# Two ways to turn the tokens of x: four transposes on the matrix engine, or block loads and one block transpose on VectorE

### What does this kernel compute?

```python
# x: (64, 64, 256), cat: (64,), W: (32, 256, 256), We: (8, 256, 256)
h = einsum('bti,bio->bto', x, W[cat]) + b[cat][:, None, :]
logits = einsum('btd,ed->bte', h, gate_w)
top_val, top_idx = top_k(logits, 2)
top_w = softmax(top_val)
y_all = einsum('btd,edm->btem', h, We)
ffn = sum(take_along_axis(y_all, top_idx) * top_w)
out = x + ffn
```

### What was edited?

x is loaded a second time, by four DMAs for each group. Each takes 32 of the feature columns out of every 128 into 32 partitions. A partition then holds tokens 32 apart, in runs of 32 floats (128 bytes). `nc.vector.transpose` transposes each block of 32 by 32 within its partitions, and the result is x with the features on partitions, as `cond` needs it. The transposes on PE, their PSUM tile and the copies on ACT are gone. The plain loads of x stay, since the sum begins with x, but their place in SP's order is later at the start. The ring of blocks holds three groups.

```diff
+XBRING = 3
+Q = 32
...
+        x_blk = sb("x_blk", [P, XBRING, K, G * P // Q, Q])
+        x_turn = sb("x_turn", [P, K, G, P])
...
+            def load_x_blocks(g):
+                rows = x_t[g * G:(g + 1) * G].rearrange("n (c j) (k a i) -> a j k (n c) i", j=Q, k=K, i=Q)
+                for a in range(P // Q):
+                    sp.dma_start(x_blk[a * Q:(a + 1) * Q, g % XBRING], rows[a]).then_inc(xblk_in[g % XBRING], 16)
...
-            load_x(0)
+            load_x_blocks(0)
             sp.wait_ge(cats_in, 16)
             load_w(0)
             load_we(0)
             load_we(1)
-            load_x(2)
+            load_x_blocks(1)
             load_we(2)
-            load_x(3)
             load_we(3)
+            load_x(0)
             load_we(4)
             load_w(1)
-            for u in range(2 * G, 4 * G):
-                load_x(u)
+            load_x(1)
+            load_x_blocks(2)
             load_w(2)
-            for u in range(4 * G, XRING):
+            for u in range(2, XRING):
                 load_x(u)
             for u in range(TILES):
                 if u % G == 0 and u // G + WRING < GROUPS:
 
                     sp.wait_ge(conded, u // G + 1)
                     load_w(u // G + WRING)
+                if u % G == 0 and u // G + XBRING < GROUPS:
+                    sp.wait_ge(xturn_ok, u // G + 1)
+                    load_x_blocks(u // G + XBRING)
                 sp.wait_ge(added, (u + 1) * E)
                 sp.dma_start(out_t[u], acc[:, u % RING, 1, :]).then_inc(stored[u % RING], 16)
...
-            def x_copy(g):
-                act.wait_ge(turned, g + 1)
-                if g >= 1:
-                    act.wait_ge(conded, g)
-                nc.scalar.activation(x_turn[:], ps_turn[:], ACT.Copy).then_inc(xturn_ok, 1)
...
+            def x_blocks(g):
+                dve.wait_ge(xblk_in[g % XBRING], (g // XBRING + 1) * 16 * P // Q)
+                if g >= 1:
+                    dve.wait_ge(conded, g)
+
+                nc.vector.transpose(x_turn[:].rearrange("p k g t -> p (k g t)"),
+                                    x_blk[:, g % XBRING].rearrange("p k c i -> p (k c i)")).then_inc(xturn_ok, 1)
...
+            x_blocks(0)
             dve.wait_ge(gatehi_ok, 1)
...
+            x_blocks(1)
             cond_sum(0)
...
                 add_expert(u, 3)
                 add_expert(u, 4)
+                if u == 0:
+                    x_blocks(2)
                 if u == 1:
                     cond_sum(1)
+                    x_blocks(3)
+                if u % G == 0 and u and u // G + 3 < GROUPS:
+                    x_blocks(u // G + 3)
                 add_expert(u, 5)
...
-            def turn(g):
-                if g >= 1:
-                    pe.wait_ge(xturn_ok, g)
-                for t in range(G):
-                    u = g * G + t
-                    pe.wait_ge(x_in[u % XRING], in_x(u))
-                    for k in range(K):
-                        last = nc.tensor.transpose(ps_turn[:, t, k], x_sb[:, u % XRING, k * P:(k + 1) * P], ident[:])
-                last.then_inc(turned, 1)
...
```

More of the change, by code:

```diff
@@ L67, in build @@
         w_sb = sb("w_sb", [P, WRING, G, BT, K, D])
-        x_turn = sb("x_turn", [P, G, K, P])
+        x_blk = sb("x_blk", [P, XBRING, K, G * P // Q, Q])
+        x_turn = sb("x_turn", [P, K, G, P])
         h_tok = sb("h_tok", [P, G, D])
@@ L83, in build @@
         acc = sb("acc", [P, RING, 2, D])
-        ps_turn = pb("ps_turn", [P, G, K, P])
         ps_cond = pb("ps_cond", [P, G, D])
@@ L104, in build @@
         welo_ok = [sem(f"welo_ok{j}") for j in range(BANKS)]
-        turned = sem("turned")
+        xblk_in = [sem(f"xblk_in{j}") for j in range(XBRING)]
         xturn_ok = sem("xturn_ok")
@@ L211, in _ @@
             act.dma_start(gate_sb[:], gate).then_inc(small_in, 16)
-            act.dma_start(x_sb[:, 1, :], x_t[1]).then_inc(x_in[1], 16)
-            def x_copy(g):
-                act.wait_ge(turned, g + 1)
-                if g >= 1:
-                    act.wait_ge(conded, g)
-                nc.scalar.activation(x_turn[:], ps_turn[:], ACT.Copy).then_inc(xturn_ok, 1)
             def h_copy(g):
@@ L246, in we_high @@
                                      ACT.Copy).then_inc(wehi_ok, 1)
-            x_copy(0)
             act.wait_ge(pre_pe, 1)
@@ L258, in _ @@
             h_copy(0)
-            x_copy(1)
             we_high(0)
@@ L267, in _ @@
             h_copy(1)
-            x_copy(2)
             exp_second(1)
@@ L271, in _ @@
             h_copy(2)
-            x_copy(3)
             exp_second(2)
@@ L278, in _ @@
                     h_copy(g + 2)
-                if g + 3 < GROUPS:
-                    x_copy(g + 3)
                 exp_second(g * G + 1)
@@ L436, in cond @@
                             last = nc.tensor.matmul(ps_cond[b * T:(b + 1) * T, t, :],
-                                                    x_turn[:, t, k, b * T:(b + 1) * T], w_sb[:, g % WRING, t, b, k],
+                                                    x_turn[:, k, t, b * T:(b + 1) * T], w_sb[:, g % WRING, t, b, k],
                                                     start=(k == 0), stop=(k == K - 1))
@@ L470, in _ @@
             pe.wait_ge(ident_ok, 1)
-            turn(0)
             pe.wait_ge(small_in, 16 * 3)
@@ L482, in _ @@
             cond(0)
-            turn(1)
             pe.wait_ge(pre_copied, 2)
@@ L492, in _ @@
                     cond(2)
-                    turn(3)
                 experts(u, 3)
@@ L499, in _ @@
                     cond(1)
-                    turn(2)
                 g = u // G + 1
@@ L507, in _ @@
                         cond(g + 2)
-                    if g + 3 < GROUPS:
-                        turn(g + 3)
 def kernel(x, itok_B_0_30, L0_cond_W, L0_cond_b, L0_ffn_gate_w, L0_ffn_We):
```

### What did one profiled run look like?

How to read it: one execution, slowest core, us unless ns; L and a number is a source line. 1 busy time by engine, 2 the same in 40 slices (tenths; PEclk the granted TensorE clock), 3 DMA queues, 4 the chain that set the end, 5 groups by cost and what they waited for, 6 DMA issues and landing times.

```text
span 249.8 us, 4367 instructions
## 1 busy us (share of the span) xinstructions
PE 234.5 (94%) x1350; PEld 189.0 (76%) x1350; DVE 173.9 (70%) x600; ACT 41.3 (17%) x89; POOL 21.6 (9%) x24
## 2 busy tenths in 40 slices
PE   4638999999999999999999999999999999999994
PEld 2226777888878787887878787887878788888883
DVE  0029565685868688585868679595868768599885
ACT  3143123002020301102020300202030200201000
POOL 1010002002020200102020200202020100202000
PEclk9999999999999999999999999999999999999999
DMA  4997721516134251514334152525233050000001
GB/s 124 290 359 230 232 78 43 168 45 188 63 107 149 65 171 52 182 42 139 116 117 138 56 157 64 161 72 145 90 90 120 30 163 21 24 21 21 22 30 35
DMA packets 28936, 27.59 MB, mean 110 GB/s; under 512 B 2250, under 2 KB 28914, under 8 KB 28914
## 3 DMA queue, kind: packets, MB, share of 16 engines
q1 hardware_dynamic: 28658, 27.14, 35.0%
q10 hardware_dynamic: 256, 0.18, 0.2%
HBM read 23.12 MB, written 4.19 MB: 109 GB/s over the span
## 4 chain that ended last, share of the span: by engine, by line
PE 86%; DVE 5%; SPq 3%; DMA 2%; ACT 1%; issue 1%; POOL 1%; DVEq 0%
PE ps_exp L466 69%; PE ps_cond L436 11%; PE ps_turn L424 3%; PE ps_back L447 3%; DVE acc L361 2%; DMA x_sb<-x_dram 2%; DVE we_lo L368 2%; SPq L151 1%; SPq L145 1%; SPq L146 1%; DVE h_f L299 1%; POOL h_lo L201 1%; ACT h_hi L232 1%; DMA cats<-cat_dram 0%; ACT we_hi L245 0%
## 5 line engine op out<-in xcount | busy, mean ns | idle before, releaser
L361 DVE SCALAR_TENSOR_TENSOR acc<-ps_exp,wt,acc 128x256 f32<-128x256 f32 x224 | 107.4, 479 | 44.7 <-PE ps_exp L466 41.0
L466 PE MATMUL ps_exp<-we_hi,h_hi 128*128 128x512 f32 (+2 forms) x320 | 114.6, 358 | 4.4 <-POOL h_lo L201 3.1
L466 PE MATMUL ps_exp<-we_lo,h_hi 128*128 128x512 f32 (+2 forms) x320 | 112.8, 353 | 0.0
L466 PE MATMUL ps_exp<-we_hi,h_lo 128*128 128x512 f32 (+2 forms) x320 | 112.4, 351 | 0.0
L466 PEld LDWEIGHTS ps_exp<-we_hi,h_hi 128*128 128x128 f32 x320 | 60.8, 190 | 14.5 <-POOL h_lo L201 3.9
L466 PEld LDWEIGHTS ps_exp<-we_hi,h_lo 128*128 128x128 f32 x320 | 60.9, 190 | 8.7
L466 PEld LDWEIGHTS ps_exp<-we_lo,h_hi 128*128 128x128 f32 x320 | 60.8, 190 | 8.4
L201 POOL TENSOR_TENSOR h_lo<-h_f,h_hi 128x512 fp32r<-128x512 f32 x16 | 20.7, 1291 | 206.0 <-ACT h_hi L232 206.0
L436 PE MATMUL ps_cond<-w_sb,x_turn 128*64 128x256 f32 x256 | 33.2, 402 | 1.1 <-DMA w_sb<-W_dram 1.1
L239 ACT ACTIVATE ex<-top 128x1 f32<-128x1 f32 x32 | 9.4, 295 | 143.3 <-DVE top L309 143.3
L436 PEld LDWEIGHTS ps_cond<-w_sb,x_turn 128*64 128x64 f32 x256 | 17.5, 141 | 11.8 <-issue 4.1
(11 more groups left out here) (29 smaller groups left out, 60.5 us busy)
## 6 DMA issues: line engine op xcount, KB each, us to landing
w_sb<-W_dram SPq DMA_DIRECT2D x64, 256.0 KB, 2.8
out_dram<-acc SPq DMA_DIRECT2D x32, 128.0 KB, 1.7
x_sb<-x_dram SPq DMA_DIRECT2D x31, 128.0 KB, 2.2
we_f<-We_dram SPq DMA_DIRECT2D x8, 256.0 KB, 4.5
x_sb<-x_dram ACTq DMA_DIRECT2D x1, 128.0 KB, 2.1
bias_sb<-bias_dram ACTq DMA_DIRECT2D x1, 32.0 KB
cats_all<-cat_dram ACTq DMA_DIRECT2D x1, 8.0 KB
cats<-cat_dram SPq DMA_DIRECT2D x1, 0.2 KB
```

What stands on the lines that cost most here:

```text
L361: nc.vector.scalar_tensor_tensor(out=acc[:, j, e % 2, :], in0=ps_exp[bank][:, at:at + D], scalar=wt[:, j, e:e + 1], in1=before, op0=ALU.mu ...
L466: last = nc.tensor.matmul(ps_exp[bank][:, 0:width], h[:, j, t, k, :], w[:, k, cols], start=(n == 1), stop=(n == 3 * K))
```

### How long did it take before?

| | before |
|---|---|
| time, median of 3 (lowest to highest) | 251.93 us (251.52 to 252.34) |
| the profiled execution: time, span | 251.6 us, 249.8 us |
| PE busy | 234.5 us (94%) |
| DVE busy | 173.9 us (70%) |
| ACT busy | 41.3 us (17%) |
| DMA queue of SP and its share of 16 engines | 28658 packets, 27.14 MB, 35.0% |
| PE share of the chain that ended last | 86% |
| from issue to landing, median: a w_sb load of 256 KB, an x_sb load of 128 KB | 2.8 us, 2.2 us |
| ACT copy x_turn from PSUM | x16, 591 ns each |
| DVE addition h_f, 128x512 f32 | x16, 684 ns each |
| PE transposes of x | x64, 11.9 us busy |

### What was predicted before the run?

PE was taken to bound the steady part at 14.2 us a group; a closed loop of waits would add 5.5 us a group, about 69 us, and the start 4 us, giving 325 us, range 288 to 380 us.

### What happened to the run time?

New time over old: 1.2131, so slower.

The changed kernel takes 304.99 us (median of 4 runs, 303.96 to 307.34) against 251.95 us before (4 runs). The ratio is 1.2131, with a 95% interval of 1.2095 to 1.2167: slower by 21%. The span of the profiled execution went from 249.8 to 303.0 us, so 53.2 us are to be explained.

What follows compares the result with a forecast made beforehand.

Steps and rivals of the forecast that it cites:

- The place of the loads: On SP, block loads follow the group's weight loads, issued until 89.49 us; DVE reaches that group's transpose at 89.58 us.
- The closed loop: DVE waits for blocks, PE lacks free banks, SP's next loads wait for DVE's last addition: period 17.6 to 21.6 us.
- landing term: The loop's part from about 84.2 us to the landing of the block loads: 9.3 to 13.3 us.
- the price of a short packet: 2048 runs of 128 bytes at 49 ns per packet fill 16 engines for 6.2 us, landing near 97.5 us.
- The start: At the kernel's start, block loads stand ahead of weights, which adds some 4 us.
- What the change gives back: Removing 0.59 us of x transposes per group from PE would give back about 7.7 us over 13 steady groups.
- Transpose and ACT: DVE gains one 128x512 transpose per group, estimated at 0.7 us; the ACT copy is off the path.
- The other side: Blocks land as fast as DVE reaches them or PE's lead hides the wait: about 245 us; chance of faster 0.05.

### Why was the prediction right?

**The main cause.** SP issues the block loads in the same tile in which DVE needs them, the first of a group, behind 3.8 us of weight issues, and DVE executes in order. In a steady group DVE waited 5.28 us for them, and 85.6 us in the whole kernel with the start. The additions behind the transpose came late, PE found no free banks, and SP's next loads, which stand behind the wait for DVE's last addition, were late in turn: a group took 18.1 us in place of 14.2 us. Moving nothing but the transpose on DVE by one tile took the time from 304.99 to 252.73 us; moving nothing but the block loads by one group gave 253.4 us; changing the order of block and weight loads gave 251.78 us. With the loads left in their place but made of two long-run DMAs a group in place of four short-run ones (a kernel that computes something else) the time was still 284.59 us. So the short runs and the four issues cost some 20 us as long as the loads stand where they do; placed well, the kernel with all its short runs is within 2 us of the kernel before (251.5 us). The Trainium skill, "PSUM — Partial Sum Buffer", section "Engine vs sequencer instructions", says that the queue of VectorE is strictly first in, first out. By that rule all the additions behind the transpose must wait with it, and the trace agrees: the addition behind it began only at 113.63 us, as the transpose ended, though PE had filled its bank by 108.0 us.

**The place of the loads: right.** The prediction read that the blocks would be asked for at 89.49 us, when DVE wants them at 89.58 us. In the changed kernel they are issued at 108.33 us and DVE wants them at 107.71 us.

**The closed loop: right in form, its landing term too long in the middle.** The prediction had 9.3 to 13.3 us from the release of SP to the landing, 0.7 us for the transpose and 7.6 us for DVE's rest, a period of 17.6 to 21.6 us, with 5.5 us more per group as its middle. One reading in it was off: it counted from 84.2 us, where SP's store issue ended, while DVE's last addition had ended at 83.83 us.

```profile
83.36 0.47 DVE L361 SCALAR_TENSOR_TENSOR acc<-ps_exp,wt,acc 128x256 f32<-128x256 f32 x1
83.86 0.34 SPq L177 DMA_DIRECT2D out_dram<-acc  x1
```

From the last addition its terms give 9.7 to 13.7 us and a period of 18.0 to 22.0 us. Measured: 10.20 us to the start of the transpose (102.79 to 112.99 us) and 7.93 us from there to the last addition, 18.13 us in all, 3.9 us more than 14.19. Two sizes inside the 10.20 us were off, in opposite directions. The four issues took 2.65 us and not the 1.8 us assumed. The landing came 2.0 us after the last of them, where the prediction allowed 2.2 to 6.2 us, and there the mis-sized term is the price of a short packet: it let 2048 runs cost the 49 ns each that the queue's share gave before. The 33936 packets added (62594 less 28658, 32768 of them the short runs) raised the engines' busy time by 468 us (38.5% of 303.0 us less 35.0% of 249.8 us, times 16), which is about 14 ns each by this estimate. So 12 groups cost 47 us in place of the 69 us forecast.

**The start: right in direction, too small.** The prediction had 4 us, without a working; the start got longer by 6.8 us. The transpose of the fourth group waited 7.64 us for its blocks, until 45.28 us, behind the added issues. With two long-run loads a group in place of four short-run ones, in the same place, the start was 8.3 us shorter, and SP's issues of the first four groups' blocks took 3.63 us in place of 11.27 us. Those 7.6 us are most of it, so the number and price of SP's issues is what made the start long. In the sum this error, 3 us too small, offsets a little of the 22 us by which the loop was too large: 325 us was forecast, and 304.99 us measured.

**What the change gives back: nearly right.** 0.59 us of transposes leave PE per group. With the steady wait gone, by the transpose moved one tile later, the period was 13.75 us, 0.44 us under 14.19: the expert products took 11.43 us in place of 11.29 us. Why they do was not tried. In the changed kernel itself nothing of it showed, since there the loop and not PE set the period.

**Transpose and ACT: right.** The transpose takes 711 ns (0.7 us was the estimate). The ACT copies were called off the path, and the period fell by no more than PE's transposes.

**The other side.** The prediction gave 245 us if the waits were hidden. With the transpose moved one tile later, and the steady waits gone, the kernel took 252.73 us, since the longer start (+6.5 us) used up what the removed transposes gave (0.44 us in each of the steady groups). Whether an order with a short start would make the kernel faster than before was not tried.

### What carries over to other kernels?

When work moves from an engine's own data to data that a DMA brings, place the request in the issuing queue and the need in the consumer's queue on one time axis before anything else: here they stood 0.6 us apart in the wrong order, and a buffer ring of three did not help, because the loads were issued no earlier than a ring of one would have allowed: at 108.33 us, when the transpose of the group before had begun at 94.9 us. An engine that waits in order delays everything behind the wait, and if the issuing queue waits for that work, each group pays the whole way once more. What such a change removes from the busiest engine (here 0.44 us a group) must also pay for the added issues at the start (here 6.5 us), or it gains nothing even when well placed.

### What did the runs show of the hardware?

- A load of 64 KB in 512 runs of 128 bytes took SP 0.63 us to issue, against 0.43 us for a plain 128 KB load, and landed in 2.8 us (median) against 2.2 us. By an estimate from the queue's shares, an added packet, nearly all of them such short runs, took about 14 ns of one DMA engine, and a packet of the kernel before, of about 1 KB, 49 ns. By bytes that is 9 against 19 bytes per ns. The Trainium skill, "DMA: Bandwidth & Descriptors", section Specifications, asks for 512 bytes or more for full rate; the rate per byte here agrees in direction, and yet it was not what set the time: with the same short runs and the transpose one tile later the kernel took 252.73 us.
- Each weight load costs SP 0.96 us (3.82 us for four) and not 0.43 us, since registers are loaded ahead of each (L148, 10% of the chain of the changed kernel).
- The block transpose on DVE takes 711 ns for 128x512 f32, near the 684 ns of an addition of that size that reads PSUM.
- The granted clock fell in some turns of the changed kernel. By windows, PE was busy for 0.33 us of the 3.00 us from 93.70 us on, and in the 2.00 us from 96.70 us the clock was 0.50, which is 1.2 of 2.4 GHz, then 0.68 for 2.00 us, and 1.00 again:

```profile
core 0: us, PE busy (x) PEld busy (x) DVE busy (x) ACT busy (x) POOL busy (x), PEclk, DMA share, GB/s
93.70:96.70 3.00, 0.33 (x2) 0.00 (x0) 1.81 (x8) 0.30 (x1) 0.00 (x0) 0.98 0.19 30
96.70:98.70 2.00, 1.97 (x5) 1.58 (x6) 1.89 (x10) 0.00 (x0) 0.00 (x0) 0.50 0.09 33
98.70:100.70 2.00, 2.00 (x12) 1.81 (x11) 1.86 (x5) 0.00 (x0) 0.00 (x0) 0.68 0.32 98
```

  A group later PE waited about as long (2.64 us before its product at 114.87 us) and the clock stayed at 1.00. The period was 18.1 us in both, since DVE, and not PE, set its length: it was busy for 1.89 and 1.86 us of the two stretches of 2.00 us with the lower clock.
